# Moving two batches' preparations ahead, adding third score banks and spreading and keeping feed-forward matmuls in a transformer kernel

## The chip, the cores and the metric

The kernel runs on one core of one Trainium2 chip. The metric is the device time of one execution in microseconds (us). The work is spread over five queues with their own order: TensorE (PE), VectorE (DVE), ScalarE (ACT), GpSimd (POOL) and SyncE (SP), which here issues all DMA transfers. Engines wait for each other with semaphores that the program writes out by hand.

## What is computed

Eight sequences of 512 positions and 512 channels pass through four layers, and each sequence has a condition vector of 128 numbers:

```
x = x + act_quant(val * gelu(gate)) @ ternary(down).T     # layer 0: val, gate = up(rmsnorm(x) * scale(cond))
x = x + relu(x @ Wd_b.T + bd) @ Wu_b.T + bu               # layer 1: Wd_b, Wu_b = base + 0.1 * (cond @ hyper weights)
x = (layernorm(x) * w + b + tanh(cond @ lin)) * w + b     # layer 2
x = x + alpha * attention(ada_rmsnorm(x))                 # layer 3: 16 heads of 32 channels
x = x + alpha2 * swiglu(ada_rmsnorm(x))                   #          2048 hidden channels
```

In layer 0, `down` is rounded to -1, 0 or 1 times a scale, and the product ahead of it is rounded to 8 bits for each position. Float32 products that must be exact to more than 16 bits are made of three float16 matmuls: high by high, high by low, low by high.

## The kernel before

A batch is one sequence. Channels lie on the 128 partitions, in four chunks (C = 4); the 512 positions lie along the free axis.

**Layer 0** (function `layer0`) is a block of its own that is written out for batches 0 to 7. A batch has 16 slots (NJ); a slot is 24 up matmuls (lines 446 to 448), a GELU on ACT (line 581) and a product h on DVE (line 783). The down matmuls of the batch before stand at slots 8, 10, 12 and at the end. The norm of the next batch is made beside it: squares at slot 11, root and normalise at slot 13, and for batch 0 normalise (lines 624 and 627) at slot 14, ahead of `down_scale` (lines 658 to 662), which releases the ternary rounding: POOL (line 362), then DVE (line 669), then ACT (line 540). Between the slots run chunks: 128 that compute the adapter's weights of all batches from the hyper weights (stored to `hyper_out`), and 32 that split the attention and feed-forward weights into high and low halves (ACT line 533, DVE line 673) and store them. They go through a ring of halves that SP loads ahead. After the last batch's slots come its quantisation, its down matmuls (line 489) and the store of y.

**Layers 1 to 3** (function `layers123`) are a second block, which starts at 947.3 us. For each batch there is first a *preparation* in ten steps, each with its own matmuls: step 0 the adapter's down part (line 1298), steps 1 to 4 its up part (1303), step 5 the centring (1307), steps 6 and 7 the first inverse and its spreading (1312, 1318), steps 8 and 9 the second. Between them work DVE (`adapter_weights` line 1690, `adapter_out` 1699, `centre` 1707, `scale_by_inverse` 1719, `condition` 1730, `a_low` 1737), ACT (relu 1501, squares 1508, root 1513, `a_high` 1518) and POOL (`add_chunks`, lines 1266 and 1268). For batch 0 all of this stands by itself at the start of the block, in order, and then come the projections q, k and v (lines 1326 to 1328) and transfers that stack q and k for the scores (`qs`, `ks`).

Then follow eight *steps*, one for each batch b, of 90 slots (NSLOT). Slot by slot a step makes the scores of a head (`scores`, line 1387, 4 tiles to a head) for the row maxima (DVE line 1757), and two slots later or more the transposed scores (line 1403), their exponentials (ACT line 1540), a high part (ACT line 1549) and a low part (POOL line 1280); then `weigh` (lines 1416, 1418) multiplies with v. Every 16 slots the maxima of four heads are shifted (`negative_max`, lines 1767 and 1770), turned to rows on PE (`rows`, line 1394) and copied by ACT (line 1531), and four heads' outputs are turned (`turn`, line 1428). Scores use two banks of the PSUM tensor `ps_s`, transposed scores two of `ps_t`; the feed-forward part uses the two of `ps_f`. The preparation of batch b + 1 lies in the slots of step b:

```
PREP_AT = [4, 7, 9, 11, 13, 18, 27, 30, 41, 44]
SUM_AT = [14, 23, 37]
SQUARE_AT = [21, 35]
HIGH_AT = 50
```

The feed-forward part of batch b - 1 is 24 units of 24 matmuls (line 1379). In step b the first 24 matmuls stand ahead of slot 0 and the other 552 are spread evenly over the 180 half slots, so a half slot has about three, whatever else stands in it:

```
def ffn_end(tau):
    return FFN_FIRST + (FFN_MM - FFN_FIRST) * (tau + 1) // (2 * NSLOT)
```

Step 0 has no feed-forward part beside it and leaves `ps_f` idle. After a step comes a *boundary*: k of the next batch, the last turn, o, q, the sum of squares (line 1435) with its inverse (DVE lines 1819 and 1828), scaling (1835, 1841) and v. Steps and boundaries 1 to 6 are a hardware loop (`Fori`) on each of the five engines; step 0, the last step with its shorter boundary, and the feed-forward part of batch 7, which stands alone, are written out. SP loads the units' weights into four slots of `wring`; the order of its loads is the order in which they are written.

Of the kernel before, what the change touches and what calls it, by code (L numbers as in the profile page):

```python
# [30 lines left out]
P = 128  # L31
# [25 lines left out]
CHUNKS = SPLIT_FIRST + SPLITS  # L57
CHUNK_SLOTS = [b * NJ + j for b in range(1, NB) for j in range(NJ - 1)][5:-3]
# [14 lines left out]
def chunks_in(b, j):  # L73
# [5 lines left out]
    return range(first, end)  # L79

# [39 lines left out]

CN_NORM, CN_LIN, CN_AG, CN_AB, CN_AA, CN_FG, CN_FB, CN_FA = range(8)
# [4 lines left out]
def layer0(nc, t, dram):  # L126
# [5 lines left out]
    with ExitStack() as ctx:  # L132
# [12 lines left out]
        x_next = sb("x_next", [P, C, S])  # L145
# [12 lines left out]
        inv_col = sb("inv_col", [P, 4])  # L158
        hyw_hi = sb("hyw_hi", [P, 2, HALF], F16)
# [65 lines left out]
        lin_done = sem("lin_done")  # L225
        split_stored = [sem(f"split_stored{i}") for i in range(2)]
# [10 lines left out]

        condw = h[:, 0:8, :]
        base_b = h[:, 8:10, :]

        with nc.Block() as block:  # L241

            @block.sync
            def _(sp):
# [7 lines left out]
                for n in range(SETUP_HALVES):  # L252
# [65 lines left out]
                def batch(b, last):  # L318
# [28 lines left out]
                for i in range(2):  # L347
                    sp.wait_ge(hy_stored[i], 16 * NB)
                    sp.wait_ge(split_stored[i], 16 * stored_before(SPLITS - 2 + i))

            @block.gpsimd
            def _(pool):
# [8 lines left out]
                for n in TERNARY_ORDER:  # L361
                    nc.gpsimd.tensor_scalar(down_half(n), down_half(n), w_scale[:], 1.0, ALU.mult, ALU.min)\
                        .then_inc(ternary_pool, 1)

            @block.tensor
            def _(pe):
# [62 lines left out]

                def batch(b, last):  # L430
                    first = isinstance(b, int) and b == 0
                    for j in range(NJ):
# [50 lines left out]
                spread(NB - 1)  # L483
                pe.wait_ge(h_done, NJ * NB)
# [10 lines left out]
            def _(act):  # L495
# [46 lines left out]

                def keep_max(p):
# [29 lines left out]
                def batch(b, last):  # L573
                    first = isinstance(b, int) and b == 0
                    for j in range(NJ):
# [18 lines left out]
                        if j == 11 and not last:  # L594
                            squares(b + 1)
                        if j == 13 and not last:
# [10 lines left out]
            def _(dve):  # L607
# [70 lines left out]
                def hyper_out(z):  # L678

                    dve.wait_ge(hy_mm, 4 * z + 4)  # L680
                    if z >= 4:
# [4 lines left out]
                                            AX.X, ALU.add).then_inc(hy_copied, 1)  # L686

# [87 lines left out]
                def batch(b, last):  # L775
                    first = isinstance(b, int) and b == 0
                    for j in range(NJ):
# [14 lines left out]
                        else:  # L792
                            for g in chunks_in(b, j):
                                chunk_low(g)
                            for g in slot_before(b, j, 2):
# [6 lines left out]
                        if j == 11 and not last:  # L802
                            add_squares(b + 1)
                        if j == 13 and not first and not last:
                            normalise(b + 1)
                        if first:
# [7 lines left out]
                            if j == 14:  # L814
                                normalise(b + 1)
# [1263 lines left out]
```

## Time and profile before

| | us |
|---|---|
| median of 3 runs | 3016.38 |
| lowest and highest run | 3014.59, 3022.22 |
| the profiled execution | 3018.7 |
| its span, first to last instruction | 3016.7 |

PE is busy 2753.9 us of the span (91%), DVE 1901.4 (63%), ACT 1335.8 (44%), POOL 670.4 (22%); the mean granted TensorE clock is 0.958. Layer 0 takes the first 947 us, the preparation and projections of batch 0 run to 1046, step 0 to 1208, and the loop from 1255 to 2687. A busy share is a mean over stages that have different limits, so it is read by stage. "Idle before" is time in which an engine stood ahead of an instruction, with the instruction whose end released it behind an arrow. A granted clock of 1 is 2.4 GHz and 0.5 is 1.2 GHz; values between are means over a stretch.

### The profile page before, as it was taken

To read this page: it belongs to the slowest core of one execution; us is meant where nothing else is said; L and a number is where in the kernel's file an instruction comes from. 1 tells how busy PE (TensorE), PEld (TensorE's weight loads), DVE (VectorE), ACT (ScalarE), POOL (GpSimd) and SP (SyncE) were. 2 spreads that over 40 slices of the span, in tenths; PEclk is the share of its full clock that TensorE was granted. 3 is DMA by queue.
4 is the path that set the end of the run, shared out by engine and by line. 5 is a ranking of instruction groups with operands and counts; after the bars stand their busy time and mean duration, and the time that the engine had idled before them with its cause. 6 is when DMAs were issued, how large, how long until landed. Compare 5 with 4: busy or idle time off the path is not lost. (4 is left out here: it accounts for less than half of the span.)

```text
span 3016.7 us, 46898 instructions
## 1 busy us (share of the span) xinstructions
PE 2753.9 (91%) x17909; PEld 1344.7 (45%) x17938; DVE 1901.4 (63%) x2575; ACT 1335.8 (44%) x1804; POOL 670.4 (22%) x323
## 2 busy tenths in 40 slices
PE   8799999999984566999999999999999999999989
PEld 4344454454432223444444444444444544444434
DVE  4778778778764255567467477467476566656542
ACT  3333333333321147267357447436536626626621
POOL 0400000000000046044035125215305404504400
PEclk9999999999997766999999999999999999999999
DMA  5544444445662400522622532442342262252222
GB/s 189 182 144 168 148 136 164 154 133 187 232 178 91 132 15 1 154 78 64 169 75 73 145 101 71 121 131 71 104 144 69 85 168 71 71 161 71 85 77 91
DMA packets 181618, 354.68 MB, mean 118 GB/s; under 512 B 46592, under 2 KB 104064, under 8 KB 175104
## 3 DMA queue, kind: packets, MB, share of 16 engines
q1 hardware_dynamic: 181376, 351.41, 37.4%
q8 instruction: 158, 2.59, 0.4%
q14 instruction: 84, 0.69, 0.1%
HBM read 280.05 MB, written 54.53 MB: 111 GB/s over the span
## 5 line engine op out<-in xcount | busy, mean ns | idle before, releaser
L1280 POOL TENSOR_TENSOR split_p<-prob,split_p 128x1024 f16<-128x1024 f32 x256 | 548.4, 2145 | 645.9 <-ACT split_p L1549 645.5
L1379 PE MATMUL ps_f<-f_hi,wring 128*128 128x512 f16 x2048 | 667.7, 382 | 17.4 <-DVE f_lo L1841 10.5
L1757 DVE TENSOR_REDUCE q_max<-ps_s 128x1 f32<-128x512 f32 x512 | 348.8, 685 | 114.0 <-PE ps_s L1387 112.2
L1540 ACT ACTIVATE prob<-ps_t 128x512 f32<-128x512 f32 x512 | 299.4, 592 | 266.0 <-PE ps_t L1403 235.9
L446 PE MATMUL ps_u<-h_hi,up_hi 128*128 128x512 f16 x1024 | 389.7, 381 | 25.6 <-DVE h_lo L635 21.2
L1379 PE MATMUL ps_f<-f_lo,wring 128*128 128x512 f16 x1024 | 391.3, 382 | 0.0
L448 PE MATMUL ps_u<-h_hi,up_lo 128*128 128x512 f16 x1024 | 389.8, 381 | 0.0
L447 PE MATMUL ps_u<-h_lo,up_hi 128*128 128x512 f16 x1024 | 389.7, 381 | 0.0
L1379 PEld LDWEIGHTS ps_f<-f_hi,wring 128*128 128x128 f16 x2048 | 200.4, 98 | 266.1 <-issue 27.9
L1379 PE MATMUL ps_f<-g_hi,wring 128*128 128x512 f16 x1024 | 311.3, 378 | 0.0
L581 ACT ACTIVATE gelu<-ps_u 128x512 f32<-128x512 f32 x128 | 76.2, 596 | 483.1 <-PE ps_u L448 483.0
L1549 ACT ACTIVATE split_p<-prob 128x1024 f16<-128x1024 f32 x256 | 270.6, 1057 | 28.7 <-ACT prob L1540 14.9
L1387 PE MATMUL ps_s<-ks,qs 96*128 96x512 f16 x512 | 206.4, 404 | 46.4 <-DVE q_max L1757 8.8
L1403 PE MATMUL ps_t<-qs,ks 104*128 104x512 f16 x512 | 206.8, 407 | 10.2 <-ACT prob L1540 10.1
L673 DVE SCALAR_TENSOR_TENSOR hyw_lo<-ring,hyw_hi 128x1024 f16<-128x1024 f32 x160 | 190.6, 1220 | 29.2 <-ACT hyw_hi L533 28.9
L1871 DVE TENSOR_TENSOR g_lo<-g,g_hi 128x512 f16<-128x512 f32 x128 | 158.7, 1240 | 76.3 <-ACT g_hi L1577 72.9
L1379 PE MATMUL ps_f<-g_lo,wring 128*128 128x512 f16 x512 | 193.8, 379 | 0.0
L783 DVE SCALAR_TENSOR_TENSOR h<-ps_u,gelu 128x512 f32<-128x512 f32 x128 | 88.1, 689 | 148.9 <-ACT gelu L581 146.8
L533 ACT ACTIVATE hyw_hi<-ring 128x1024 f16<-128x1024 f32 x160 | 162.4, 1049 | 42.2 <-DMA split_gh<-hyw_lo 28.6
L1255 POOL MEMSET mean<- 128x128 f32 x1 | 0.2, 205 | 799.5 <-POOLq L241 799.5
L1577 ACT ACTIVATE g_hi<-g 128x512 f16<-128x512 f32 x128 | 79.6, 622 | 205.6 <-DVE g L1865 205.6
L446 PEld LDWEIGHTS ps_u<-h_hi,up_hi 128*128 128x128 f16 x1024 | 100.6, 98 | 144.4 <-issue 27.3
(212 smaller groups left out, 4384.1 us busy)
## 6 DMA issues: line engine op xcount, KB each, us to landing
ring<-in_hyper SPq DMA_DIRECT2D x128, 512.0 KB, 4.3
wring<-split_gh SPq DMA_DIRECT2D x128, 512.0 KB, 3.3
wring<-split_attn SPq DMA_DIRECT2D x64, 512.0 KB, 4.3
wring<-split_out SPq DMA_DIRECT2D x64, 512.0 KB, 3.8
qs<-split_p SPq DMA_DIRECT2D x96, 128.0 KB, 4.4
ks<-split_p SPq DMA_DIRECT2D x96, 128.0 KB, 4.9
x_next<-in_x SPq DMA_DIRECT2D x8, 1024.0 KB, 6.9
ring<-in_up SPq DMA_DIRECT2D x16, 512.0 KB, 4.5
```

Source lines behind the costliest of these rows:

```text
L446: nc.tensor.matmul(bank, hi, h0_hi[:, c, :], start=(c == 0), stop=False)
L447: nc.tensor.matmul(bank, hi, h0_lo[:, c, :], start=False, stop=False)
L448: mm = nc.tensor.matmul(bank, lo, h0_hi[:, c, :], start=False, stop=(c == C - 1))
L533: nc.scalar.activation(hyw_hi[:, g % 2, :], ring[:, g % RING, :], ACT.Copy, scale=HW_SCALE if g < SPLIT_FIRST else W_SCALE).then_inc(hyw_h ...
L673: nc.vector.scalar_tensor_tensor(out=hyw_lo[:, g % 2, :], in0=ring[:, g % RING, :], scalar=HW_SCALE if g < SPLIT_FIRST else W_SCALE, in1=h ...
L1280: nc.gpsimd.tensor_tensor(p_lo[:, h % 2, two, :], prob[:, two, :], p_hi[:, h % 2, two, :], ALU.subtract).then_inc(p_lo_done, 1)
L1379: mm = nc.tensor.matmul(ps_f[:, bank, :], lo if term == 2 else hi, r_lo if term == 1 else r_hi, start=(q == 0), stop=(q == count - 1))
L1387: nc.tensor.matmul(ps, qs[0:3 * DH, h, qb * P:(qb + 1) * P], ks[0:3 * DH, h, :], start=True, stop=True).then_inc(is_filled(b, ("s", n), la ...
L1403: nc.tensor.matmul(ps, ks[0:KROWS, h, kb * P:(kb + 1) * P], qs[0:KROWS, h, :], start=True, stop=True).then_inc(is_filled(b, ("t", n), last ...
L1540: nc.scalar.activation(prob[:, kb, :], ps, ACT.Exp, scale=SCORE_SCALE)\
L1549: nc.scalar.activation(p_hi[:, h % 2, two, :], prob[:, two, :], ACT.Copy).then_inc(p_hi_done, 1)
L1757: nc.vector.tensor_reduce(q_max[:, gp % 2, qb, r:r + 1], ps, AX.X, ALU.max)\
```

## The change

Seven edits are made together.

- Layer 0 normalises batch 1 earlier: for batch 0 the squares stand at slot 5 and root and normalise at slot 7 (`norm_at`), and x[1] is loaded at half 8 of the up weights in place of half 15.
- The ten preparation steps of batch 0 move into the slots 2 to 15 of layer 0's last batch (`first_prep` on PE, ACT and DVE, three sums on POOL). They use the hyper chunks' bank `ps_hy` and buffer `hy_out` and the buffer `x_next`, which is now shared by the two blocks as `sq`. SP loads y[0] and the adapter's delta of batch 0 at the start of that batch, ahead of its chunks, and stores x3[0] after them. At the start of the second block only the last additions remain (four operations on ACT, four on DVE).
- Steps 0 to 5 of batch 1's preparation stand between the projections of batch 0 (`HEAD`); the other four stand at slots 3, 6, 16 and 19 of step 0, with its POOL sum, squares and `a_high` at slots 12, 9 and 26.
- In the projections of batch 0 and in step 0 the scores and the transposed scores have a third bank each, the two of `ps_f`; rows are turned two slots later there (`row_slot`). `negative_max` waits until three scores are emptied, where it waited for two. At step 1 PE waits until both third banks are emptied.
- The feed-forward matmuls are spread by what a half slot has left (`rooms`): the work of scores, preparation (`PREP_WORK`), weighing (5), rows (2) and turns (6) is counted in matmuls, and what is over a half slot's share is a debt of the next. Slots 0 to 3 get 8 matmuls in place of 6, slots 5, 45 and 61 none, and the slots from 64 on more.
- In the last step four units (`HELD`) of batch 6 are kept back for the last boundary: one before the turn, one before o, one before the sum of squares, one after it. The o weights are loaded as units 22 and 23 of the order (`LAST_O`), DVE adds the kept outputs (`add_out`) between its other operations there, and batch 6 is stored later.
- The hardware loops over steps 1 to 6 are written out on all five engines.

The diff, cut to its core (the bank rings are renamed throughout, and most waits are renumbered):

```diff
+NORM_FIRST, NORM_REST = (5, 7), (11, 13)
...
-                    if n == UP_HALVES - 1:
+                    if n == UP_HALVES // 2:
                         sp.wait_ge(h0_ready, C)
                         sp.dma_start(x_next[:], dram["x"][1]).then_inc(x_next_in, 16)
...
+                    else:
+                        sp.wait_ge(h0_ready, C * NB)
+                        sp.dma_start(x_next[:], dram["y"][0]).then_inc(first_in, 16)
+                        for i in range(2):
+                            sp.wait_ge(hy_stored[i], 16 * NB)
+                        sp.dma_start(hy_out[:].rearrange("p i b m -> p (i b) m"),
+                                     dram["hyper_out"][:, :, :, 0, :].rearrange("a i p m -> p (a i) m"))\
+                            .then_inc(first_raw_in, 16)
                     for g in batch_chunks(b):
                         stream(g + RING)
+                    if last:
+                        sp.wait_ge(first_x3, C)
+                        sp.dma_start(dram["x3"][0], x_next[:]).then_inc(first_stored, 16)
...
+                def first_prep(j):
+
+                    if j == 3:
+                        pe.wait_ge(first_in, 16)
+                        pe.wait_ge(first_wb, 1)
+                        pe.wait_ge(hy_copied, 4 * NB)
+                        for c in range(C):
+                            mm = nc.tensor.matmul(ps_hy[:, 0, :], first_wbs[:, c * P:(c + 1) * P], x_next[:, c, :],
+                                                  start=(c == 0), stop=(c == C - 1))
+                        mm.then_inc(first_mm, 1)
...
+                    if j in (10, 14):
+                        k = (j - 10) // 4
+                        pe.wait_ge(first_total, 2 + k)
...
+                            if last and j < NJ - 1:
+                                first_prep(j)
...
-                        if j == 13 and not last:
+                        if j == norm_at(b)[1] and not last:
                             sum_squares(b + 1)
...
+ALONE_PREP_AT = [None] * (MEAN_STEP + 1) + [3, 6, 16, 19]
+ALONE_SUM_AT = [None, None, 12]
+ALONE_SQUARE_AT = [None, 9]
+ALONE_HIGH_AT = 26
+HEAD = [("q", (0, 1, 2, 3)), ("prep", (0,)), ("k", (0, 1)), ("prep", (1, 2)), ("k", (2, 3)), ("prep", (3, 4)),
+        ("v", (0, 1)), ("prep", (5,)), ("v", (2, 3))]
+HELD = 4
+PREP_WORK = [16, 4, 4, 4, 4, 4, 5, 5, 5, 5]
+LAST_O = 22
...
+def rooms(last):
...
+    end = FFN_MM - (HELD * UNIT_MM if last else 0) - FFN_FIRST
+    share = (sum(other) + end) / (2 * NSLOT)
+    room = [0]
+    debt = 0
+    for w in other:
+        left = share - w - debt
+        debt = max(0, -left)
+        room.append(room[-1] + int(1000 * max(0, left)))
+    return room
...
+def ffn_end(tau, last=False):
+
+    end = FFN_MM - (HELD * UNIT_MM if last else 0)
+    room = ROOM_LAST if last else ROOM
+    return FFN_FIRST + (end - FFN_FIRST) * room[tau + 1] // room[-1]
...
+def row_slot(b, gp):
+
+    return 16 * gp + (18 if b == 0 else 16)
...
+        parts += [(b, step_order(b), 3 if b == 0 else 2), (b, boundary_order(b), 2)]
...
+        banks = {"s": [ps_s[:, 0, :], ps_s[:, 1, :], ps_f[:, 0, :]], "t": [ps_t[:, 0, :], ps_t[:, 1, :], ps_f[:, 1, :]]}
...
-                for i, name in enumerate("qk"):
-                    for half in range(2):
-                        load(None, 2 * i + half, attn_src(name, half))
-                store_residual(0)
+                load(None, 0, attn_src("q", 0))
+                load(None, 1, attn_src("q", 1))
+                load_next(1)
+                load(None, 2, attn_src("k", 0))
+                load(None, 3, attn_src("k", 1))
...
-                with sp.Fori(1, NB - 1) as b:
+                for b in range(1, NB - 1):
                     step(b, False)
                     boundary(b, UNITS)
...
+                    if b == 1:
+                        for ring in "st":
+                            pe.wait_ge(emptied[ring][2], RING_TOTAL[ring, 2])
...
+                    held(20)
+                    turn(b, GROUPS - 1, True)
+                    held(21)
+                    for key in ("turn_hi", "turn_lo"):
+                        wait_emptied(pe, b, (key, GROUPS - 1))
+                    project(b, "o", LAST_O, True)
+                    held(22)
+                    sum_squares(b)
+                    held(23)
...
                 pe.wait_ge(presets, 2)
-                for k in range(PREP_STEPS):
-                    prep(None, 0, k)
-                pe.wait_ge(a_done, 1)
-                for i, name in enumerate("qkv"):
-                    project(None, name, 2 * i)
+                for name, groups in HEAD:
+                    if name == "prep":
+                        for k in groups:
+                            prep(0, 1, k)
+                    else:
+                        project(None, name, 2 * "qkv".index(name), groups=groups)
...
-                    wait_all_emptied(dve, b, [("s", 16 * gp + 14), ("s", 16 * gp + 15)], last)
+                    wait_all_emptied(dve, b, [("s", 16 * gp + i) for i in (13, 14, 15)])
...
+                    if last:
+                        add_out(b - 1, 1, 0)
+                    else:
                         for gg in range(3):
                             project_low(b, "k", gg)
```

## Rows read from the trace of the kernel before

**Rows 1.** The page, the span in 40 slices: busy tenths of PE

```profile
PE   8799999999984566999999999999999999999989
```

**Rows 2.** Busy time by stage: length, busy us (instructions), clock, DMA share, GB/s

```profile
808.00:947.30 139.30, 113.72 (x506) 52.02 (x509) 88.65 (x79) 29.23 (x36) 0.01 (x1) 0.92 0.52 159
947.30:1008.85 61.55, 19.40 (x51) 11.06 (x51) 17.73 (x20) 15.53 (x11) 11.14 (x8) 0.58 0.23 77
1008.85:1046.32 37.47, 33.93 (x144) 14.70 (x145) 8.30 (x12) 7.17 (x12) 0.00 (x0) 0.91 0.68 154
1046.32:1086.52 40.20, 21.82 (x45) 6.49 (x45) 20.80 (x29) 3.83 (x3) 3.63 (x2) 0.67 0.24 79
1086.52:1207.84 121.32, 77.71 (x687) 39.96 (x686) 63.55 (x114) 87.50 (x114) 75.09 (x36) 0.61 0.02 10
1255.00:1492.94 237.94, 226.28 (x1502) 110.63 (x1503) 149.66 (x237) 125.02 (x173) 79.89 (x38) 0.99 0.36 105
```

**Rows 3.** The timeline, 108 to 128 us: start, duration, engine, line, idle before

```profile
108.82 3.34 DVE L624 RECIPROCAL rstd<-rstd 128x512 f32<-128x512 f32 x1
...
115.37 3.71 POOL L362 TENSOR_SCALAR hyw_hi<-hyw_hi,w_scale 128x1024 f32<-128x1024 f32 x1 [114.28 <-DVE w_scale L662]
...
127.32 0.59 PE L446 MATMUL ps_u<-h_hi,up_hi 128*128 128x512 f16 x1 [15.96 <-DVE h_lo L635]
```

**Rows 4.** Groups by line, 808 to 947.3 us: busy, mean ns, idle before

```profile
L533 ACT ACTIVATE hyw_hi<-ring 128x1024 f16<-128x1024 f32 x19 | 20.1, 1056 | 38.0 <-DMA split_gh<-hyw_lo 26.2 <-DMA split_out<-hyw_lo 11.8
```

**Rows 5.** The timeline, 947 to 1009 us

```profile
985.67 2.29 DVE L1719 TENSOR_TENSOR xa<-xa,ps_s 128x2048 f32<-128x2048 f32 x1 [2.17 <-PE ps_s L1318]
987.99 1.92 DVE L1730 TENSOR_SCALAR xa<-xa,w,tar 128x512 f32<-128x512 f32 x4
...
1008.85 0.61 PE L1326 MATMUL ps_s<-a_hi,wring 128*128 128x512 f16 x1 [8.60 <-DVE a_lo L1737]
```

**Rows 6.** The page, DMA issues: KB each, median us to landing

```profile
wring<-split_attn SPq DMA_DIRECT2D x64, 512.0 KB, 4.3
```

**Rows 7.** Groups by line and form, 947.30 to 1086.52 us

```profile
L1298 PE MATMUL ps_s<-xa,wb 128*128 128x512 f32 x16 | 11.2, 867 | 26.9 <-DVE wb L1690 18.6 <-DVE q_max L1757 8.2
...
L1303 PE MATMUL ps_s<-dn,wb 128*128 128x512 f32 x16 | 8.3, 622 | 2.4 <-DVE q_max L1757 1.5 <-ACT dn L1501 0.8
```

**Rows 8.** Groups by line, 1086.52 to 1207.84 us

```profile
L1280 POOL TENSOR_TENSOR split_p<-prob,split_p 128x1024 f16<-128x1024 f32 x32 | 68.0, 2134 | 51.8 <-ACT split_p L1549 51.8
L1540 ACT ACTIVATE prob<-ps_t 128x512 f32<-128x512 f32 x64 | 35.9, 590 | 24.6 <-PE ps_t L1403 16.4 <-POOL split_p L1280 8.1
...
L1549 ACT ACTIVATE split_p<-prob 128x1024 f16<-128x1024 f32 x32 | 33.8, 1057 | 2.6
L1757 DVE TENSOR_REDUCE q_max<-ps_s 128x1 f32<-128x512 f32 x44 | 29.3, 685 | 13.7 <-PE ps_s L1387 13.4
```

**Rows 9.** Busy time by stage, the end of step 0

```profile
1193.90:1207.84 13.94, 8.09 (x108) 5.30 (x109) 3.34 (x11) 9.06 (x14) 10.59 (x5) 0.62 0.00 1
```

**Rows 10.** The timeline, 1166 to 1177 us

```profile
1173.45 2.11 DVE L1767 TENSOR_SCALAR neg_max<-q_max 128x16 f16<-128x16 f32 x1
```

**Rows 11.** Waits of PE, 1969.0 to 2208.7 us: total, times, longest

```profile
PE ps_s L1428 <- DVE sq L1719: 2.3, 1, 2.3
...
PE ps_f L1379 <- issue: 1.6, 1, 1.6
```

**Rows 12.** Waits of PE, 2840 to 2900 us

```profile
PE ps_f L1379 <- DVE f_lo L1841: 6.6, 1, 6.6
PE ps_av L1435 <- DVE sumsq_c L1819: 3.7, 1, 3.7
```

**Rows 13.** The page: instructions, and the queues that carry them

```profile
span 3016.7 us, 46898 instructions
...
q8 instruction: 158, 2.59, 0.4%
q14 instruction: 84, 0.69, 0.1%
```

More of the change, by code:

```diff
@@ L916, in bank_uses @@
     for slot in range(NSLOT):
         if slot < TILES:
-            s.append(("s", slot))
+            order.append(("s", ("s", slot)))
         if T_LAG <= slot < T_LAG + TILES:
-            t.append(("t", slot - T_LAG))
-        if slot % 16 == 0 and 16 <= slot <= TILES:
-            s.append(("row", slot // 16 - 1))
-        if slot in PREP_AT and not last:
-            s.append(("prep", PREP_AT.index(slot)))
+            order.append(("t", ("t", slot - T_LAG)))
+        for gp in range(GROUPS):
+            if slot == row_slot(b, gp):
+                order.append(("s", ("row", gp)))
@@ L925, in bank_uses, with boundary_order @@
+        if slot in prep_at(b) and not last:
+            order.append(("s", ("prep", prep_at(b).index(slot))))
         for gp in range(GROUPS - 1):
             if slot == turn_slot(gp):
-                s += [("turn_hi", gp), ("turn_lo", gp)]
-    for i in ("turn", "o") if last else ("k", "turn", "o", "q", "v"):
+                order += [("s", ("turn_hi", gp)), ("s", ("turn_lo", gp))]
+    return order
+def boundary_order(b):
+    order = []
+    for i in ("turn", "o") if b == NB - 1 else ("k", "turn", "o", "q", "v"):
@@ L943, with ring_uses @@
-FIRST = first_uses()
-STEADY = bank_uses(False)
-LAST = bank_uses(True)
-BASE = {"s": 16, "t": 6}
-PER = {"s": 94, "t": 72}
-assert sum(v[0] == "s" for v in STEADY.values()) == PER["s"] and sum(v[0] == "t" for v in STEADY.values()) == PER["t"]
+            order += [("s" if g < 2 else "t", (i, g)) for g in range(4)]
+    return order
+def ring_uses():
+    head = [("s" if i == "prep" or g < 2 else "t", (i, g)) for i, gs in HEAD for g in gs]
+    parts = [(None, head, 3)]
+    for b in range(NB):
+        parts += [(b, step_order(b), 3 if b == 0 else 2), (b, boundary_order(b), 2)]
+    table, latest, count = {}, {"s": -1, "t": -1}, {(r, k): 0 for r in "st" for k in range(3)}
+    for b, order, banks in parts:
+        for ring, key in order:
+            k = latest[ring] = (latest[ring] + 1) % banks
+            table[0 if b is None and key[0] == "prep" else b, key] = ring, k, count[ring, k]
+            count[ring, k] += 1
+    return table, count
@@ L951, in layers123 @@
+RING_USES, RING_TOTAL = ring_uses()
 def layers123(nc, t, dram):
@@ L1281, in step @@
                                                     p_hi[:, h % 2, two, :], ALU.subtract).then_inc(p_lo_done, 1)
-                        if slot in SUM_AT and not last:
-                            add_chunks(b + 1, SUM_AT.index(slot))
+                        if slot in sum_at(b) and not last:
+                            add_chunks(b + 1, sum_at(b).index(slot))
                 step(0, False)
-                with pool.Fori(1, NB - 1) as b:
+                for b in range(1, NB - 1):
                     step(b, False)
@@ L1675, in _ @@
                 boundary(0, False)
-                with act.Fori(1, NB - 1) as b:
+                for b in range(1, NB - 1):
                     step(b, False)
@@ L1985, in _ @@
                 boundary(0, False)
-                with dve.Fori(1, NB - 1) as b:
+                for b in range(1, NB - 1):
                     step(b, False)
```

551 lines of the change are left out of this document (351 added, 200 removed).

## The prediction

> **What bounds the kernel now.** I began with the page's slices: TensorE is at nine tenths nearly everywhere, but at four to six in slices 13 to 16 [rows 1]. Where PE is full, only less PE work helps, and the change removes none. So the next view was busy time by stage [rows 2]. A step with its boundary (from 1255.00) takes 237.94 us with 226.28 of PE at a granted clock of 0.99: little is left there. From 947.30 to 1207.84 it is different. The preparation of batch 0 takes 61.55 us with 19.40 of PE; slots 0 to 20 of step 0 take 40.20 with 21.82; the rest of step 0 takes 121.32 with 77.71 of PE at a clock of 0.61, near the lower level of 1.2 GHz, with ACT busy 87.50 and POOL 75.09. The sum lies mostly here. The profiled execution (3018.7 us, span 3016.7) is 2.3 us above the median of 3016.38; I sum against its own time and take 2.3 off at the end.
>
> **1. Normalise of batch 1 ahead (layer 0, batch 0).** PE stands 15.96 us before line 446 at 127.32; ahead of it DVE spends 6.55 us between the start of the reciprocal (108.82) and the release of POOL's ternary work (115.37) [rows 3]. With squares at slot 5 and root at 7 the reciprocal and the four products behind it are gone from there; three small operations and an h product stay. Then the ternary chain POOL, DVE, ACT still ends last, earlier by as much. I take 5 of the 6.55. Against it: x[1] (1 MB) is now loaded amid the up weights; at the 159 GB/s of the last batch [rows 2] that is 6.6 us if the ring of halves loaded ahead does not cover it. **−5** (−6 to +2).
>
> **2. Batch 0's preparation inside layer 0's last batch.** PE runs in order, so what the start of the next block gains is first paid here: 19.40 us of PE at a clock of 0.58, and at the 0.92 of the last batch 19.40 × 0.58/0.92 = 12.2. PE idles 25.6 of the 139.30 us there, but mostly in the tail, where only the last step comes. SP issues two loads, y[0] and the adapter's delta, 1.5 MB, ahead of the split chunks; behind them stand the chunks' loads and stores, for which ACT already waits 26.2 and 11.8 us [rows 4]. At 159 GB/s they are 9.4 us of transfer. Ends: 9 (some steps fall into idle time) and 24 (PE work and transfer in full, plus a wait for the adapter's weights). I take the PE work and a third of the transfer, as PE has its own loads done by then: **+16**. DVE (88.65 of 139.30 busy) has room for its part; if it hadn't, the h products would come late and PE with them.
>
> **3. The start of the block.** PE's first q matmul is at 1008.85, behind the subtraction that ends the preparation, 61.55 us into the block [rows 5]. After, the q weights are SP's first loads; such a load lands 4.3 us after its issue [rows 6], so PE starts about 5 us in, at 952.5. The projections are 33.93 us of PE [rows 2], some 2.5 more from a clock that starts low. Between them stand steps 0 to 5 of batch 1: half of 11.2 and of 8.3, 9.8 us at the low clock, and the centring [rows 7]; at the higher clock I take 7.8. First scores at 952.5 + 33.9 + 2.5 + 7.8 = 996.7, where they were at 1046.32: **−50**. Bounds: −46 if the stacking transfers come late now that less stands behind k, −54 if the steps fall into waits. Batch 1's two loads stand on SP ahead of k's weights; if those land late, all of k waits.
>
> **4. Step 0.** Slots 0 to 20 lose the wait for batch 1's weights and its first six steps. What is left is DVE's: 21 row maxima at 0.685 [rows 8], and two scalings and conditionings, as batch 0's 2.29 + 1.92 [rows 5], and a row shift: 14.4 + 8.4 + 1.2 = 24. I take 26 of the 40.20: −14. Then the heads: POOL's work is 2 × 2.13 = 4.27 a head, ACT's 4 × 0.59 + 2 × 1.06 = 4.48 [rows 8], and the last three heads, with no preparation in them, took 13.94, or 4.65 each [rows 9]. Third banks let PE run further ahead of both. Of ACT's 87.50, 17.8 is not heads' work; the squares and roots in it move ahead and I keep 11, with 4 for collisions: 16 × 4.65 + 15 = 89 of 121.32, −32. A collision is in the trace: DVE's shift of 16 columns took 2.11 us while POOL's product of 2.13 ran [rows 10]. **−46** (−30 to −56).
>
> The Trainium skill, "SBUF — State Buffer", section "SBUF: two separate sides", says that VectorE and GpSimd hold a shared port pair by an exclusive lock, the loser blocking for the whole instruction. The 2.11 us agree; by it, a fuller POOL catches every small DVE operation of the new step 0, and I would put some 6 us more here, −40.
>
> **5. Steps 1 to 6.** PE idles 11.7 us of 237.94; in the step that starts at 1969 the longest waits are 2.3 before the second turn and 1.6 of issue at the jump back [rows 11]. Written out, five jumps go: at most 5 × 1.6 = 8, and as part of it is a wait that stays, −6.5. The spreading moves matmuls and removes none: slots that get more shrink their waits; those that get none (5, 45, 61, or 28 and 32 with a preparation or a row turn) lose the matmuls that stood ahead of a wait. I put one more 1 us stall per step, +6, half of the 2.3 that one place already costs. **About 0** in all (−15 to +25: all six steps with 2.3 more twice). That the row shift now waits for three scores emptied costs nothing: DVE empties them itself, in order.
>
> **6. Last boundary.** The longest gaps are 6.6 before f_lo and 3.7 before the sum of squares [rows 12]; with the smaller ones and the low clock behind each I count 17. A kept unit is 24 matmuls at 33.93/144 × 0.91 = 0.214 [rows 2], 5.1 us, so four outlast them. Of the last gap 3.4 stays, as DVE has the kept units' additions ahead of its scaling, and 2 for the clock: −11. The last step, with fewer matmuls to fill its waits: +2. **−9** (−14 to −6).
>
> **Sum:** −5 + 16 − 50 − 46 + 0 − 9 = −94; 3018.7 − 94 = 2924.7, at the median 2922.
>
> **Rivals.**
> *The third banks have nothing to cover.* At the low clock PE's own work is 77.71/16 = 4.9 us a head, over ACT's 4.48. Then only the preparation's shares leave the heads, 6.8 of ACT and 75.09 − 68.0 = 7.1 of POOL, −14, and −8 before them: step 0 gives −22, 2946. For it: the clock of 0.61. Against: the 4.65 of the last three heads, on two banks. Chance 0.15.
> The Trainium skill, "TensorE: Matmul & The Clock Gate", section "A second HAM failure mode: psum-queue depth-cycling", holds that short idling while PSUM banks are cycled makes the clock swing and costs throughput; by it this rival gains, and the 0.61 agrees.
> *Spreading opens waits.* Some seven places a step lose cover, and one of 2.3 us shows already; +5 a step, 6 × 5 = +30: 2952. Against: the same waits stand in both orders, with the same matmuls around them. Chance 0.12.
> *PE holds its upper clock.* Step 0 then comes to POOL's floor, 16 × 4.27 + 9 = 77 (−12 more), the moved preparation costs 9 (−7), and the jumps pay in full (−6): 2897. For it: a clock of 0.99 wherever PE is fed. Chance 0.13.
> *Slower: the written-out code arrives late.* 46898 instructions came in 158 + 84 packets [rows 13], 194 each; PE's 3005 of a step are 15.5 packets. If each stalled PE for the jump's 1.6 us, that is 25 us a step and 149 in six: 3071. It decides from 94/149 on, 10 of 15.5 packets. Against: layer 0, written out already, keeps PE at eight or nine tenths from its third slice on [rows 1]. Chance 0.03.
> The Trainium skill, "Runtime: NRT & Kernel Launch", section "Instruction fetch mechanics", says that sequential code is prefetched while a taken branch can force a stall; by it this rival has no force.
> *A part doesn't do what it says*: k's weights come so late that the block's start gains 20 less, 2942. Chance 0.02.
>
> **How the numbers follow.** My forecast, 2900 to 2944, has 0.55. The range goes from 2885 to 2958 and takes in the middle of the first three rivals. A measurement of this kernel can tell about 0.3%, 9 us, from no change. All cases but the slower one lie over 50 us under before: faster 0.95, same 0.02 (several bad bounds together), slower 0.03.
>
> **What would show it.** In the profile after: the wait ahead of batch 1's up matmuls near 11 us; layer 0's last batch some 16 us longer, with f32 matmuls in it; the first scores 49 us after the block's start; slots 0 to 20 near 26 us and the rest of step 0 near 89; each later step within 2 us of 238; the last wait before f_lo near 3. I am wrong if step 0 keeps over 140 us, if steps 1 to 6 move by over 4 us each, or if waits of issue appear in them.

## The result and the profile after

The changed kernel takes 2963.61 us (median of 4 runs, 2962.49 to 2965.61) against 3019.24 of the kernel before in the same session: a ratio of 0.9818, interval 0.9801 to 0.9835. It is 55.6 us faster; the forecast was 94 us faster. The range ended at 2958, so the result lies 6 us outside it, on the slow side.

First the page of the changed kernel: its span and instructions, the 40 slices for PE and its clock, and the queues that carry instructions.

```profile
span 2962.8 us, 44073 instructions
...
PE   8899999999986869989989989998998998999999
...
PEclk9999999999998879999999999999999999999999
...
q8 instruction: 143, 2.34, 0.3%
q14 instruction: 59, 0.48, 0.1%
```

Slices 13 to 16, which stood at 4, 5, 6, 6 [rows 1], are now 6, 8, 6, 9: the hole is mostly gone. But where before all slices from 17 to 38 showed a 9, there are now six 8s, at 18, 21, 24, 28, 31 and 34, about a step apart. Something new happens once in each step.

The view of busy time by stage tells what each stage gave. These windows of the changed kernel are, in order: start of the second block to the first scores; slots 0 to 20 of step 0; its rest; its boundary; steps 1 to 6 with boundaries; the last step to the end.

```profile
955.37:1001.82 46.45, 40.41 (x163) 17.73 (x163) 16.54 (x23) 19.61 (x23) 5.17 (x5) 0.91 0.76 193
1001.82:1025.49 23.67, 17.95 (x59) 9.09 (x59) 18.03 (x31) 6.38 (x6) 5.99 (x4) 0.57 0.34 133
1025.49:1119.37 93.88, 60.37 (x656) 31.29 (x655) 56.15 (x107) 78.40 (x107) 68.05 (x32) 0.75 0.00 1
1119.37:1170.55 51.18, 50.40 (x230) 22.33 (x228) 24.83 (x35) 17.08 (x26) 0.00 (x0) 0.95 0.61 157
1170.55:2644.17 1473.62, 1383.47 (x9050) 672.31 (x9048) 893.71 (x1416) 760.26 (x1038) 478.58 (x228) 0.97 0.34 101
2644.17:2962.80 318.63, 304.11 (x1867) 143.52 (x1865) 166.97 (x264) 126.99 (x182) 68.17 (x32) 0.99 0.25 86
```

Set against the same stages of before [rows 2], with the predicted terms:

| stage | before | after | moved | predicted |
|---|---|---|---|---|
| batch 1's first up matmul (line 446, now 536) at | 127.32 | 121.82 | −5.5 | −5 |
| second block starts at | 947.29 | 955.37 | +13.6 beyond that | +16 |
| its start to the first scores | 99.03 | 46.45 | −52.6 | −50 |
| slots 0 to 20 of step 0 | 40.20 | 23.67 | −16.5 | −14 |
| the rest of step 0 | 121.32 | 93.88 | −27.4 | −32 |
| boundary of step 0 | 51.07 | 51.18 | +0.1 | 0 |
| steps 1 to 6 | 1431.85 | 1473.62 | **+41.8** | **0** |
| last step to the end | 325.94 | 318.63 | −7.3 | −9 |
| sum | | | −53.9 | −94 |

The sum is the difference of the spans, 3016.7 − 2962.8. Every stage but one came within 5 us of its term. Steps 1 to 6 carry the whole miss.

The lines behind the first rows of that table, from the timeline: the up matmul that waited 15.96 us [rows 3],

```profile
121.82 0.58 PE L536 MATMUL ps_u<-h_hi,up_hi 128*128 128x512 f16 x1 [9.91 <-DVE h_lo L757]
```

the first q matmul, which stood behind the whole preparation at 1008.85 [rows 5] and now waits only for its weights, 5.3 us into the block,

```profile
960.66 0.58 PE L1561 MATMUL ps_s<-a_hi,wring 128*128 128x512 f16 x1 [15.20 <-DMA wring<-split_attn]
```

and in layer 0's last batch the first moved preparation matmul with what it waits for.

```profile
822.15 1.06 ACT L626 ACTIVATE hyw_hi<-ring 128x1024 f16<-128x1024 f32 x1 [2.49 <-DMA split_gh<-hyw_lo]
...
823.24 1.22 DVE L795 SCALAR_TENSOR_TENSOR hyw_lo<-ring,hyw_hi 128x1024 f16<-128x1024 f32 x1 [1.27 <-ACT hyw_hi L626]
824.38 1.22 DVE L824 SCALAR_TENSOR_TENSOR hy_out<-hy_out,base 128x1024 f32<-128x1024 f32 x1
...
825.70 4.61 PE L486 MATMUL ps_hy<-x_next,hy_out 128*128 128x512 f32 x5 [5.84 <-issue]
```

The last line shows a wait of 5.84 us put down to "issue", with no releaser. Read upwards: DVE makes the adapter's weights (line 824) at 824.38, right behind the low part of a split chunk (795), which waits for ACT's high part (626), which waits for a store. PE starts as line 824 ends. So the moved step is tied to the split chunks through DVE's order.

The last wait before f_lo, 6.6 us before [rows 12], is now 3.1 as its longest, in the view of PE's waits from 2832 us on (in total, times, longest):

```profile
PE ps_f L1614 <- DVE f_lo L2098: 4.2, 3, 3.1
```

Now a middle step. PE's waits of the step from 1661.46 to 1906.97:

```profile
PE ps_s L1629 <- DVE neg_max L2027: 4.2, 2, 4.1
PE ps_s L1663 <- DVE x_next L1976: 1.8, 1, 1.8
PE ps_s L1622 <- DVE o_lo L2059: 1.6, 1, 1.6
...
PE ps_s L1663 <- DVE q_max L2014: 1.3, 1, 1.3
...
PE ps_f L1614 <- DVE f_lo L2098: 0.8, 1, 0.8
```

The wait of 4.1 us before the row turn (line 1629, two entries, 4.2 in all) and the three around the turn, 1.3 + 1.8 + 1.6, have taken the place of a 2.3 and a 1.7. The wait of issue at the step's start [rows 11] is gone; 0.8 for f_lo is left. The timeline around the row turn of that step shows why PE stands there:

```profile
1726.20 2.29 DVE L1976 TENSOR_TENSOR xa<-xa,ps_s 128x2048 f32<-128x2048 f32 x1 [0.33 <-PE ps_s L1551]
...
1728.53 2.49 DVE L1987 TENSOR_SCALAR xa<-xa,w,tar 128x512 f32<-128x512 f32 x4
...
1731.87 2.12 POOL L1513 TENSOR_TENSOR split_p<-prob,split_p 128x1024 f16<-128x1024 f32 x1 [2.50 <-ACT split_p L1804]
1732.05 1.98 DVE L2027 SCALAR_TENSOR_TENSOR neg_max<-q_max,neg_max 128x16 f16<-128x16 f32 x1
...
1734.08 0.59 PE L1629 MATMUL ps_s<-ident,neg_max 128*8 128x128 f16 x4 [4.06 <-DVE neg_max L2027]
```

DVE has the scaling (2.29 us) and the conditioning (2.49) of preparation step 7 ahead of the row maximum and the shift, and the second half of the shift (line 2027) takes 1.98 us: it starts 0.18 us after POOL's product of 2.12 and ends with it. The same instruction takes 0.17 to 0.18 us in the step's other three shifts; in two of these the first half (line 2024), 0.17 us here, begins behind a POOL product and takes 1.96 and 2.02. So three of a step's four shifts are caught; in the step of [rows 11] one is. The wait recurs at this place in all six steps, with 4.06 us each time.

### The profile page after: what moved, and what is told of

Its sections match the earlier page's. It is cut to its first block and busy times, and to the rows that moved or that the text cites. A ratio compares the mean times of both kernels' runs of the same rounds, so it can differ in the third digit from the quotient of the medians.

```text
span 2962.8 us, 44073 instructions
## 1 busy us (share of the span) xinstructions
PE 2750.7 (93%) x17908; PEld 1344.4 (45%) x17938; DVE 1891.8 (64%) x2576; ACT 1343.1 (45%) x1813; POOL 671.5 (23%) x325
## 5 line engine op out<-in xcount | busy, mean ns | idle before, releaser
L1614 PE MATMUL ps_f<-f_hi,wring 128*128 128x512 f16 x2048 | 652.6, 383 | 9.6 <-DVE f_lo L2098 9.6
L2014 DVE TENSOR_REDUCE q_max<-ps_s 128x1 f32<-128x512 f32 x490 | 332.9, 685 | 144.2 <-PE ps_s L1622 141.6
L1795 ACT ACTIVATE prob<-ps_t 128x512 f32<-128x512 f32 x491 | 288.4, 593 | 231.9 <-PE ps_t L1638 217.1
L1614 PE MATMUL ps_f<-g_hi,wring 128*128 128x512 f16 x1024 | 326.3, 382 | 0.6
L1622 PE MATMUL ps_s<-ks,qs 96*128 96x512 f16 x490 | 195.6, 400 | 54.8 <-DVE q_max L2014 13.7
L1638 PE MATMUL ps_t<-qs,ks 104*128 104x512 f16 x491 | 196.1, 401 | 4.5 <-ACT prob L1795 4.5
L538 PEld LDWEIGHTS ps_u<-h_hi,up_lo 128*128 128x128 f16 x1024 | 100.5, 98 | 122.3 <-issue 2.5
```

The costliest lines, as they stand in the source:

```text
L538: mm = nc.tensor.matmul(bank, lo, h0_hi[:, c, :], start=False, stop=(c == C - 1))
L1614: mm = nc.tensor.matmul(ps_f[:, bank, :], lo if term == 2 else hi, r_lo if term == 1 else r_hi, start=(q == 0), stop=(q == count - 1))
L1622: nc.tensor.matmul(ps, qs[0:3 * DH, h, qb * P:(qb + 1) * P], ks[0:3 * DH, h, :], start=True, stop=True).then_inc(is_filled(b, ("s", n)), 1)
L1638: nc.tensor.matmul(ps, ks[0:KROWS, h, kb * P:(kb + 1) * P], qs[0:KROWS, h, :], start=True, stop=True).then_inc(is_filled(b, ("t", n)), 1)
L1795: nc.scalar.activation(prob[:, kb, :], ps, ACT.Exp, scale=SCORE_SCALE)\
L2014: nc.vector.tensor_reduce(q_max[:, gp % 2, qb, r:r + 1], ps, AX.X, ALU.max)\
```

## The experiments

All runs were set against the kernel before in their own session; the ratio's interval stands in brackets. The medians of before lie between 3017.3 and 3022.2 us in these sessions, so a difference of 5 us between two runs is not shown by their medians alone.

**Even spreading again (e1).** Only `ROOM` is replaced:

```diff
-ROOM, ROOM_LAST = rooms(False), rooms(True)
+ROOM, ROOM_LAST = list(range(2 * NSLOT + 1)), rooms(True)
```

> The changed kernel with the feed-forward matmuls of steps 1 to 6 spread evenly again, all else as changed. Theory (the spreading opened two stalls a step, 4.1 us before the row turn at slot 32 and 4.8 us around the turn at slot 45, and each drops the clock): the steps come back from 245.7 to 237.5 or 238 us, and the time to 2914 to 2922 us. Rival (the steps became longer through the written-out code, the third banks or the renumbered waits): the steps stay at 245 and the time at 2958 to 2966.

Measured: 2909.4 us, 0.9641 [0.9625, 0.9658]. The rival is out: written-out code, third banks and renumbered waits don't lengthen a step. Steps 1 to 6 together, with the columns of the table's windows:

```profile
1174.78:2594.04 1419.26, 1361.13 (x9050) 666.22 (x9049) 894.69 (x1416) 756.16 (x1038) 478.99 (x228) 1.00 0.35 105
```

The changed kernel's take 1473.62 with the same 9050 PE instructions, 54.4 us more, or 9.1 a step. Of these PE idles 32.0 more, and it is busy 22.3 more, at a granted clock of 0.97 and not 1.00. Against before's 1431.85 the rest of the change takes 12.6 off, 2.1 a step. Single steps of e1 take 235.7 to 238.3 us. At the row turn of slot 32 POOL doesn't run beside the shift, and the wait is 1.2 us and not 4.06:

```profile
1955.86 0.17 DVE L2027 SCALAR_TENSOR_TENSOR neg_max<-q_max,neg_max 128x16 f16<-128x16 f32 x1
```

**Spreading alone (e2).** The kernel before with `rooms` added and `ffn_end` reading from it:

```diff
-    return FFN_FIRST + (FFN_MM - FFN_FIRST) * (tau + 1) // (2 * NSLOT)
+    return FFN_FIRST + (FFN_MM - FFN_FIRST) * ROOM[tau + 1] // ROOM[-1]
```

> The kernel before with nothing but the new spreading, in steps 1 to 7. Theory: each of steps 1 to 6 grows by 7 to 8 us, from 238.5 to 246, and the time goes to 3058 to 3070 us. Rival (the spreading is harmless by itself, and it needs another part of the change to cost anything): 3010 to 3025.

Measured: 3078.32 us, 1.0204 [1.0187, 1.0221], 60 us slower: more than expected. In the profile steps 1 to 6 take 54.3 us more than before, as much as between e1 and the changed kernel; the last step, which has the new spreading here too, takes 3.0 more. The spreading needs nothing else of the change to cost this. The wait before the row turn is the same one, although here the shift still waits for two scores emptied and not three (in total, times, longest):

```profile
PE ps_s L1427 <- DVE neg_max L1803: 4.6, 2, 4.3
```

**Loops written out alone (e3).** `with pe.Fori(1, NB - 1) as b:` became `for b in range(1, NB - 1):` on all five engines of the kernel before.

> The kernel before with its five hardware loops written out, and nothing else. Theory: the issue waits of 1.3 to 2.4 us at the loop's jumps shrink to the wait for f_lo that is left, 0.8 us, so 0.5 to 1.6 us a jump: 3010 to 3015 us, against 3019 before. Rival (code that is executed once arrives late): slower than before by tens of us, with issue waits of PE inside the steps.

Measured: 3010.27 us, 0.9971 [0.9961, 0.9982]: 8.4 us faster. At a step's start PE waits 0.8 us for f_lo and no longer for issue:

```profile
PE ps_f L1379 <- DVE f_lo L1841: 0.8, 1, 0.8
```

The rival on late code is out, and the changed kernel takes 44073 instructions in 143 + 59 packets where there were 46898 in 158 + 84 [rows 13]. The 1.4 us a step are at the upper end of what was expected. The Trainium skill, "Runtime: NRT & Kernel Launch", section "Instruction fetch mechanics", says that prefetch is sequential and that a taken branch can force a stall. The trace agrees: the 1.6 us of issue at the jump [rows 11] are gone from PE's waits.

**The two worst places alone (e4).** The spreading stays; all row turns come two slots later, where `rooms` counts them too, and the last preparation step leaves the turn:

```diff
-PREP_AT = [4, 7, 9, 11, 13, 18, 27, 30, 41, 44]
+PREP_AT = [4, 7, 9, 11, 13, 18, 27, 30, 41, 46]
...
-    return 16 * gp + (18 if b == 0 else 16)
+    return 16 * gp + 18
```

> The changed kernel with its spreading, but the row turns of all steps two slots later (as step 0 has them) and the last preparation step at slot 46 in place of 44, away from the turn. Theory (these two places are the whole cost): the 4.1 us wait before the row turn and the waits around the turn at slot 45 go, and with them both dips of the clock; steps at 238 to 240 us, 2918 to 2932 us in all. Rival (the spreading takes cover from many small waits): steps at 243 or more, 2950 to 2962.

Measured: 2958.05 us, 0.9804 [0.9788, 0.9821], 5.6 us less than the changed kernel; the steps still take 242.9 to 245.8 us. My theory fell. The 4.1 us wait is gone, and others are there instead:

```profile
PE ps_s L1622 <- ACT qs L1786: 5.1, 3, 2.5
PE ps_s L1622 <- DVE q_max L2014: 4.1, 5, 1.0
```

Five waits on row maxima and three on the row copies, 9.2 us in all, where the changed kernel has 2.2 of these two kinds. So the waits at these two places are not the cause, though POOL still catches the shift of slot 32 here (1.98 us). PE arrives early all through the middle of the step.

**A new theory: a stretch with a length of its own.** I cut a middle step at the scores of slots 27 and 50, between which preparation steps 6 to 9, a turn and two row turns lie. The changed kernel, then the same step with even spreading (three windows each: before slot 27, the stretch, the rest; PE's busy time and count come first, then PEld, DVE, ACT, POOL, and the clock is the third figure from the end):

```profile
1906.97:1962.96 55.99, 54.99 (x238) 24.14 (x237) 40.96 (x62) 18.70 (x26) 9.59 (x6) 1.00 0.34 111
1962.96:2023.61 60.65, 49.41 (x396) 26.19 (x395) 39.35 (x66) 38.05 (x47) 31.01 (x15) 0.89 0.16 56
2023.61:2152.68 129.07, 126.31 (x878) 61.79 (x879) 68.64 (x109) 69.96 (x101) 39.17 (x19) 1.00 0.41 119
```

```profile
1886.83:1939.40 52.57, 51.36 (x221) 22.64 (x220) 40.03 (x60) 17.72 (x25) 8.39 (x4) 1.00 0.34 108
1939.40:1997.41 58.01, 51.71 (x429) 27.81 (x427) 38.80 (x69) 39.64 (x51) 32.48 (x17) 1.00 0.21 74
1997.41:2122.56 125.15, 122.80 (x861) 60.25 (x862) 70.26 (x108) 68.66 (x99) 38.95 (x18) 1.00 0.42 120
```

With the new spreading the stretch has 396 PE instructions and not 429, 33 fewer (32 by the kernel's own `rooms`), 7 us of work. It isn't shorter: 60.65 against 58.01, and its clock falls to 0.89. The 33 turn up before and after, and there PE is busy 98%, so they cost their full time: +3.4 and +3.9. In the stretch no other engine is full (DVE 39 of 58 to 61 us). PE is busy only 2.3 us less there, so some 4.6 of the 7 went to the lower clock, and it idles 4.9 more, 11.2 for 6.3.

The stretch is also longer where only its clock differs. Three of e1's six steps have it at 58.0 us, with a clock of 1.00; the other three, with the same matmuls and the same longest waits, at 59.2 to 60.5. Step 3 of e1, for one:

```profile
1702.51:1761.68 59.17, 53.21 (x429) 28.42 (x427) 38.90 (x69) 39.64 (x51) 32.48 (x17) 0.97 0.22 72
```

My theory was that the order of dependent operations sets its length: preparation matmul, DVE's scaling and conditioning, row maximum, shift, row turn, ACT's copy. If so, moving matmuls out must cost anywhere, and moving them in must pay until PE's idle 6.3 us are used. In e4, where a row turn leaves the stretch (slot 48 to 50) and the PE instructions stay (394), it takes 56.1 us; the time came back around it, 57.2 and 132.3. Two runs replace `ROOM` by weights:

```diff
+def weighted():
+    room = [0]
+    for tau in range(2 * NSLOT):
+        room.append(room[-1] + (140 if tau // 2 in (*range(27, 34), *range(43, 49)) else 100))
+    return room
...
-ROOM, ROOM_LAST = rooms(False), rooms(True)
+ROOM, ROOM_LAST = weighted(), rooms(True)
```

**More inside (e5).**

> The changed kernel with even spreading in steps 1 to 6, but a half slot of slots 27 to 33 and 43 to 48 gets 1.4 times the matmuls of any other, some 26 matmuls (5.6 us of PE) moved into them. Theory (between slots 27 and 50 the length is set by chains behind the preparation steps 6 to 9, the turn and the row turns, and PE idles 6.3 us of 58.0 there with even spreading): the stretch keeps about 58 to 60 us while the rest of the step shrinks, steps at 232 to 234 us, 2888 to 2902 us in all. Rival (the stretch is bound by what PE has to do there): the stretch grows by the 5.6 us and the steps stay at 235.7, 2906 to 2914.

**Less inside (e8)**, with 75 in slots 27 to 49 and 100 elsewhere:

> The changed kernel with even spreading in steps 1 to 6, but a half slot of slots 27 to 49 gets 0.75 times the matmuls of any other, some 28 matmuls (6.0 us of PE) moved out, wherever preparations, turns and weighing stand. Theory (the length between slots 27 and 50 does not shrink with PE's work, so what is moved out is paid elsewhere in full, and the clock falls in the waits): the stretch stays at 57 to 61 us, the rest of the step grows by 6, steps at 241 to 245, 2940 to 2965 in all. Rival (only the exact places of the changed spreading cost): steps within 2 us of 235.7, 2905 to 2922.

Measured: e5 2895.7 us, 0.9575 [0.9559, 0.959]; e8 2945.17 (one run), with steps of 242.3. Both times lie in the theory's ranges; e5's stretch, at 60.3 us, is just over its 58 to 60. The stretch and its neighbours in e5, then e8:

```profile
1875.94:1927.24 51.30, 49.59 (x212) 21.74 (x211) 38.64 (x59) 17.39 (x24) 8.83 (x5) 1.00 0.35 109
1927.24:1987.58 60.34, 56.38 (x451) 30.02 (x450) 41.22 (x69) 40.66 (x52) 31.96 (x16) 1.00 0.24 80
1987.58:2108.83 121.25, 119.85 (x849) 58.78 (x848) 64.67 (x109) 68.47 (x99) 38.38 (x18) 1.00 0.42 119
```

```profile
1897.66:1952.46 54.80, 53.64 (x233) 23.78 (x232) 41.23 (x62) 18.67 (x26) 8.73 (x5) 1.00 0.35 106
1952.46:2011.61 59.15, 48.88 (x401) 25.77 (x399) 38.69 (x63) 37.78 (x48) 31.88 (x16) 0.94 0.19 61
2011.61:2139.95 128.34, 126.14 (x878) 61.90 (x879) 68.48 (x113) 70.19 (x101) 39.65 (x19) 1.00 0.43 121
```

22 instructions more inside: the stretch grows by 2.3 us, the rest shrinks by 5.2. 28 fewer, at no special place: it grows by 1.1, with its clock at 0.94, the rest by 5.4. So the exact places of the changed spreading, e8's rival, are not what costs.

**How far it goes (e9)**: 180 in place of 140.

> As the run with 1.4 times the matmuls in slots 27 to 33 and 43 to 48 of steps 1 to 6, but 1.8 times, 47 matmuls (10 us of PE) in all moved in. Theory (PE idles 4.0 us between slots 27 and 50 with 1.4 times, so only about 2 to 3 us more can be hidden there): the stretch grows to 63 to 65 us, steps at 230 to 233 us, 2882 to 2897 in all. Rival (the idle time there is set by PE's own queue order and does not shrink further): steps at 232.9 or more, 2893 to 2905.

Measured: 2904.61 us, 0.9616 [0.9597, 0.9634], with steps of 235.2. The theory's time missed; the rival's range holds it, but not by its mechanism, as the idle time in the stretch still falls from 4.0 to 3.1 us:

```profile
1878.24:1928.67 50.43, 47.68 (x204) 20.91 (x203) 39.45 (x58) 16.59 (x23) 7.79 (x4) 1.00 0.32 101
1928.67:1992.41 63.74, 60.61 (x472) 32.18 (x470) 42.75 (x74) 41.71 (x55) 33.46 (x17) 1.00 0.26 84
1992.41:2113.48 121.07, 117.58 (x835) 57.55 (x836) 65.67 (x105) 67.80 (x97) 39.38 (x18) 1.00 0.43 120
```

The stretch grows by 3.4 us more, as expected, but its neighbours give back only 1.0: with fewer matmuls they show waits of their own, 2.8 and 3.5 us of PE idle where e5 has 1.7 and 1.4. So the cover is scarce on both sides; of the four weights that were run (0.75, 1, 1.4 and 1.8, in slots of the stretch), 1.4 is best.

**Third banks (e6) and batch 1's preparation (e7).** Both start from e1. In e6 the rings of the projections and step 0 have two banks, and step 1's wait for the third ones goes:

```diff
-    parts = [(None, head, 3)]
+    parts = [(None, head, 2)]
...
-        parts += [(b, step_order(b), 3 if b == 0 else 2), (b, boundary_order(b), 2)]
+        parts += [(b, step_order(b), 2), (b, boundary_order(b), 2)]
```

> The changed kernel with even spreading in steps 1 to 6 and two banks to a ring in the projections and step 0, as before; the row turns of step 0 stay two slots later. Theory (the third banks let PE run ahead of DVE and ACT in step 0): step 0 and its boundary grow from 169 by 8 to 20 us, 2917 to 2930. Rival (the moved preparations alone made step 0 short): within 3 us of 2909.

In e7 batch 1's preparation goes back, with its sums and squares, to the slots of step 0:

```diff
-ALONE_PREP_AT = [None] * (MEAN_STEP + 1) + [3, 6, 16, 19]
...
-HEAD = [("q", (0, 1, 2, 3)), ("prep", (0,)), ("k", (0, 1)), ("prep", (1, 2)), ("k", (2, 3)), ("prep", (3, 4)),
-        ("v", (0, 1)), ("prep", (5,)), ("v", (2, 3))]
+ALONE_PREP_AT = PREP_AT
...
+HEAD = [(name, (0, 1, 2, 3)) for name in "qkv"]
```

> The changed kernel with even spreading in steps 1 to 6 and batch 1's whole preparation at the slots of step 0 where it was before; third banks stay. Theory: the projections get shorter by 6 to 8 us and step 0 longer by 16 to 28, as PE stands behind DVE's chain again: 2918 to 2932. Rival (the third banks cover the preparation in step 0, and it matters little where it stands): 2903 to 2912.

Measured against e1's 2909.4: e6 2921.98, 12.6 more, and step 0 with its boundary takes 178.6 us, not 169.4. e7 2928.46, 19.1 more, and the same stage takes 190.7. Both parts pay by themselves, as expected.

**Weights first (e10)**, from e5: in layer 0's last batch DVE calls `first_prep(2)` before slot 2's `chunk_low`.

> The run with 1.4 times, and in layer 0's last batch DVE makes the adapter's weights of batch 0 ahead of slot 2's low part of a split chunk instead of behind it. Theory (the 5.8 us that PE stands before its first preparation matmul there come from this order: the chunk's low part waits for ACT, and ACT for stores of split chunks): 3 to 5 us of it go, 2889 to 2893 in all. Rival (the delta of the adapter lands late itself): the wait stays over 5 us, 2894 to 2897.

**The last step evenly (e11)**, from e5: `ROOM_LAST = list(range(2 * NSLOT + 1))`.

> The run with 1.4 times, and the last step spread evenly too, its four units kept back as they are. Theory (the last step has no preparation, so it has no stretch in which PE stands behind long chains; its waits of 1.0 to 1.8 us at the rows and turns shrink with more matmuls ahead of them): 1 to 4 us less, 2891 to 2895. Rival (by-room spreading suits a step without a preparation): 2896 to 2900.

**Together (e12).**

> The three repairs together: 1.4 times the matmuls in slots 27 to 33 and 43 to 48 of steps 1 to 6, the last step spread evenly, and the adapter's weights of batch 0 made ahead of slot 2's low part in layer 0's last batch. Theory (they lie in three separate stretches, so their gains add): 3 to 5 us for the weights and 5 for the last step off 2895.7, so 2884 to 2888, less if the single runs' 7 and 8 us were theirs: 2878 to 2888 us. Rival (PE's time saved early is lost again at a wait on a transfer): 2888 or more.

Measured: e10 2888.64 us, 0.9564 [0.9547, 0.958]; the 5.8 us wait (4.75 in e5) is 2.54. e11 2887.34, 0.956 [0.9542, 0.9578], better than expected: in the profiles the last step and what follows shrink from 318.7 to 313.4 us, and of the rest 3 lie ahead of the first scores, in code that e5 and e11 share. By as much does layer 0's last batch vary between kernels, so of e10's 7 us, too, only the 2 to 3 of the wait are shown. e12 2882.89, 0.9548 [0.9528, 0.9568], within its expectation: **80.7 us faster than the changed kernel and 134 faster than before**.

## Why the prediction was wrong

**Parts 1, 3 and 4 held**, each by the mechanism that was given. The normalise gave 5.5 for 5; the block's start 52.6 for 50; step 0 43.9 for 46, with more in its first slots and less in the rest. The first rival (third banks cover nothing) is refuted by e6, the third (PE holds its upper clock) by the 0.75 in the rest of step 0, and the one on late code by e3.

**Parts 2 and 6 came near their numbers in part by luck.** The moved preparation cost 13.6 for 16. From the last batch's first up matmul to the second block, PE is busy 12.7 us more, close to the 12.2 expected, but it doesn't idle more (24.9 us for 25.6), although the 5.84 us wait is new and comes from DVE's order, which had no term of its own in the +16; the wait for the adapter's weights stood only in the upper end. The rest is that the last batch starts 3.9 us earlier and not 5.5. The last boundary gave 7.3 for 9, but e11 shows that the new spreading costs 5.3 us in the last step too: spread evenly, the part would have given 12.6.

**Part 5 failed**, and there the sentence "the spreading moves matmuls and removes none", from which I went to one more stall of 1 us a step, and to nothing for the clock. Its first half is true and says nothing of time: a moved matmul is free only if the place that it leaves gets shorter by it. Between slots 27 and 50 that place doesn't. Against even spreading the moved matmuls cost 9.1 us a step and not 1: 5.3 more of idle PE and 3.7 of a lower clock, for the same instructions. By place, in the step that is cut above, 7.3 of its 10 us lie in the two neighbours and 2.6 in the stretch. So the prediction's own sign of being wrong came: steps 1 to 6 moved by 7.0 us each, over its 4. The price that I put on "lose the matmuls that stood ahead of a wait" was that of single waits from the trace of before, but those waits were short in part because the matmuls were there: 1.2 us before the row turn in e1, 4.06 here. The gain from the loops was sized right: 6.5 for a measured 8.4.

**The second rival happened.** It had the mechanism (waits open) with +5 a step; against before it was +7 a step, net of what the loops gave. I gave it 0.12 with the argument that "the same waits stand in both orders, with the same matmuls around them". They were not the same: [rows 11] show 2.3 us at the second turn although three matmuls stood in each half slot there; by `rooms`, slots 28 to 32, ahead of the row turn, get 22 matmuls and not 31, and slots 44 to 46, around the turn, 6 and not 19. A sum over the matmuls taken from slots 27 to 49 would have shown the size of the risk: 33 of them, at the pitch of [rows 2], are 7 us, on top of the 11.7 idle there already are in a step.

The rival's 5 us a step are about half of the 9.1 that the spreading cost; at the full price its middle would have stood at 2977, and the range would have held the result. That the shift waits for three scores emptied isn't what opens the wait before the row turn: e2 has it, with 4.3 us, without that.

**The shared port** was weighed for step 0 alone, where the runs gave −43.9, between my −46 and the −40 that I put on the port. It bears on steps 1 to 6 as well: the spreading shifted POOL's products in time, so that one begins 0.18 us ahead of the shift's second half, which takes 1.98 us where e1's, with no product beside it, takes 0.17. The rule of the Trainium skill, "SBUF — State Buffer", section "SBUF: two separate sides", by which the loser blocks for the whole instruction, agrees. These 1.8 us are a part of the 2.9 by which the wait before the row turn grew against e1. How much of a step's 9.1 comes this way is not shown: every spreading that lengthened the steps also has the shift of slot 32 caught (2.07 us in e2, 1.98 in e4, 1.75 in e8), and the others don't. The changed kernel has two shifts a step more caught than e1, so it is some 3.7 us at most if each costs its time. In e8's step 3, where one of its two is missing, the step is no shorter (242.3 us); e4's steps 1 and 6, which lack one, are about 2 us shorter than its others (244.0 and 242.9 for 245.5 to 245.8). And e5 gains with its shifts caught as in e1, so moving matmuls in pays without the port.

**What stays open**: whether the stretch would have kept its length at a full clock. Of the 7 us moved out of it, 4.9 came back as idle time and some 4.6 as a lower clock, and no run that moves matmuls out holds the clock, or the shared port, fixed. That its length is that of its dependent chain is argued: the four spreadings and e4 fit it, but the chain itself was not shortened.

## What to carry to other kernels

Before moving filler work out of a slot, cut the loop where dependent chains lie and ask of each stretch whether it would get shorter; where it wouldn't, its filler is nearly free there, and moving it costs its time elsewhere. A planner that counts only what the filler's own engine has to do in a slot puts the filler in the wrong place: the slots with little of PE's own work left over were here the ones in which PE waits for DVE, and these want more matmuls, not fewer, up to the weight at which the neighbours lack them (e9). And short waits in a trace are no bound for the waits after a change that takes away what kept them short.

## What was not expected of the hardware

The same wait did not always cost the clock, not even within one execution. Before the second turn PE idles 2.4 us in every step of e1, yet the granted clock of the stretch from slot 27 to 50 is 0.97, 0.94 and 0.97 in steps 1 to 3 and 1.00 in steps 4 to 6. In the kernel before the wait is 2.3 us, and the stretch reads 0.97 over 59.7 us in all six. With the new spreading, several waits within few us bring it to 0.89. And seven kernels with the same code up to the second block's first scores reached these up to 3.6 us apart (1001.82 in the changed kernel, 1005.37 in e1), with ACT waiting for stores in layer 0's last batch, where they part.
